# Joints, openings and one moved pair per chunk in a fused FFN, Mamba, FFN kernel

**Trace summary.** One profiled execution on the slowest core, in us unless ns is written; L12 is line 12 of the kernel. 1 busy time (PEld: TensorE's weight loads), 2 busy tenths in 40 slices (PEclk: granted clock), 3 DMA queues, 4 the chain that ended last, 5 costly groups with the idle time before them and its releaser, 6 DMA issues. The chain is left out here.

```text
span 977.5 us, 12715 instructions
## 1 busy us (share of the span) xinstructions
PE 817.1 (84%) x4296; PEld 566.4 (58%) x4296; DVE 719.5 (74%) x1298; ACT 424.0 (43%) x1018; POOL 674.5 (69%) x450
## 2 busy tenths in 40 slices
PE   2997878968799788878977799677798859998898
PEld 2664755647676555755655566465465536675575
DVE  5772518986789997879989899887499988953212
ACT  5421463436664443666444344566444434420100
POOL 3220019998789998969998899996599997930000
PEclk9998888979899987979998999898899989999799
DMA  9996320105210234410114301131201430014000
GB/s 305 332 273 208 87 71 18 44 0 162 56 44 1 66 97 130 119 65 1 44 62 144 94 4 44 27 95 54 86 1 44 122 115 1 1 44 108 1 1 22
DMA packets 45377, 78.02 MB, mean 80 GB/s; under 512 B 4448, under 2 KB 19040, under 8 KB 45312
## 3 DMA queue, kind: packets, MB, share of 16 engines
q1 hardware_dynamic: 40704, 60.43, 20.6%
q10 hardware_dynamic: 4608, 16.78, 5.1%
HBM read 72.87 MB, written 4.33 MB: 79 GB/s over the span
## 5 line engine op out<-in xcount | busy, mean ns | idle before, releaser
L404 POOL TENSOR_TENSOR scanbuf<-u,scanbuf 128x1024 f32<-128x1024 f32 x128 | 301.7, 2357 | 48.0 <-DVE st L836 26.3
L557 ACT ACTIVATE dA<-delta,a_sb 128x256 f32<-128x256 f32 x512 | 222.2, 469 | 231.9 <-DVE st L836 228.8
L1124 PE MATMUL acc<-wd,hT_f 128*128 128x512 f32 x448 | 223.1, 627 | 24.2 <-DVE hT_f L922 20.8
L1110 PE MATMUL gu<-xT_f,wg 128*128 128x256 f16 x1344 | 177.8, 286 | 37.3 <-DVE xT_f L813 25.0
L1110 PEld LDWEIGHTS gu<-xT_f,wg 128*128 128x128 f16 x1344 | 135.5, 102 | 111.4 <-issue 66.0
L836 DVE TENSOR_TENSOR_SCAN st<-dA,carry,scanbuf 128x256 f32<-128x256 f32 x256 | 175.9, 742 | 24.2 <-POOL scanbuf L404 14.4
L836 DVE TENSOR_TENSOR_SCAN st<-dA,scanbuf 128x256 f32<-128x256 f32 x256 | 160.5, 681 | 35.7 <-POOL scanbuf L404 17.5
L415 POOL TENSOR_TENSOR scanbuf<-scanbuf 128x512 f32<-128x512 f32 x128 | 162.4, 1269 | 17.5 <-DVE scanbuf L849 17.5
L1110 PE MATMUL gu<-xT_f,wu 128*128 128x256 f16 x1344 | 173.6, 281 | 0.0
L422 POOL TENSOR_TENSOR y<-y,scanbuf 128x512 f32<-128x512 f32 x128 | 162.5, 1269 | 10.9
L849 DVE TENSOR_TENSOR scanbuf<-st,scanbuf 128x1024 f32<-128x1024 f32 x128 | 156.7, 1224 | 5.1
(11 more groups left out here) (83 smaller groups left out, 653.4 us busy)
## 6 DMA issues: line engine op xcount, KB each, us to landing
stream<-in_wstream SPq DMA_DIRECT2D x96, 256.0 KB, 2.7
scanbuf<-bc_scratch ACTq DMA_DIRECT2D x32, 512.0 KB, 4.9
stream<-diag_scratch SPq DMA_DIRECT2D x24, 256.0 KB, 2.7
scanbuf<-in_gate_q SPq DMA_DIRECT2D x6, 512.0 KB, 5.6
scanbuf<-in_gate_s SPq DMA_DIRECT2D x6, 512.0 KB, 6.8
scanbuf<-in_up_q SPq DMA_DIRECT2D x6, 512.0 KB, 7.3
scanbuf<-in_up_s SPq DMA_DIRECT2D x6, 512.0 KB, 8.4
y<-in_down_q SPq DMA_DIRECT2D x12, 256.0 KB, 4.4
```

The source lines that it names most:

```text
L404: nc.gpsimd.tensor_tensor(wbuf[:, 2 * h:2 * h + 2, :, :], u2[:, c % 2, 2 * jj:2 * jj + 2, :].unsqueeze(2).to_broadcast([P, 2, QN, T]), bcr ...
L557: ins = nc.scalar.activation(dA[s][:, i, :], delta2[:, c % 2, 2 * jj + s, :], ACT.Exp, scale=a_sb[:, p, 2 * jj + s, QN * h + i:QN * h + i ...
L1110: ins = nc.tensor.matmul(gu[s][:, which, :], w[:, a, k, bass.ds(it * 256 + s * P, P)], xT16[:, b, k, :], start=(k == 0 and a == b), stop=( ...
L1124: ins = nc.tensor.matmul(acc[tt][:, :], hT[:, s, tt * P:(tt + 1) * P], tile(wd, it * 2 + s), start=starts, stop=ends)
```

**Old kernel.**

| what | value |
|---|---|
| median of 3 runs | 981.48 us (981.12 to 984.94) |
| the profiled execution's own time | 979.29 us |
| its span in the trace | 977.5 us |
| PE (TensorE matmul) busy | 817.1 us (84%) |
| DVE (VectorE) busy | 719.5 us (74%) |
| POOL (GpSimd) busy | 674.5 us (69%) |
| ACT (ScalarE) busy | 424.0 us (43%) |
| POOL: inputs of the scan, L404, x128 | 301.7 us, 2357 ns each |
| POOL: two sums of a duo, L415 and L422, x128 each | 162.4 and 162.5 us, 1269 ns each |
| DVE: scans, L836, x512 | 175.9 and 160.5 us, 742 and 681 ns each |
| DVE: times C, L849, x128 | 156.7 us, 1224 ns each |

**Task.**

```python
x = x + 0.5 * ffn(layernorm(x), gate_q, gate_s, up_q, up_s, down_q, down_s)   # I = 1792, int4 weights with scales
x = x + mamba(layernorm(x), ...)                                            # D = 1024, N = 16, K = 4, R = 32
x = x + 0.5 * ffn(layernorm(x), gate_q, gate_s, up_q, up_s, down_q, down_s)

def ffn(x):   return (silu(x @ Wg.T) * (x @ Wu.T)) @ Wd.T

def mamba(x):
    u, gate = split(x @ W_in.T)
    u = silu(causal_conv(u, conv_w) + conv_b)
    dt, B, C = split(u @ Wx.T, [R, R + N])
    dt, B, C = rmsnorm(dt), rmsnorm(B), rmsnorm(C)
    delta = softplus(dt @ Wdt.T + dt_bias)
    # scan over tokens, for each of 1024 channels and 16 states
    state = exp(delta_t * A) * state + (delta_t * u_t) * B_t
    y_t = sum_n(state * C_t) + u_t * D
    return (y * silu(gate)) @ W_out.T
```

**Change tried.** Six things are changed.

- Heads: in the openings of chunks 0 and 3 all eight delta matmuls go one after the other to PSUM that the scan doesn't use then (`dt_idle`), all eight softplus follow behind the first FFN tile, and the loads of B and C (`load_bc`) are issued behind them. Where they were four and four, around the second tile.
- B and C of the other two chunks are loaded behind the first four softplus.
- Joints into a stage whose norm isn't prepared: VectorE makes that norm right behind the update of x, ahead of the last 2 or 3 pieces of the last duo (`kept`).
- Joints out of `("g", 0)` and `("g", 1)`: TensorE transposes the next stage's input ahead of the last output slice, and the norm is made at tile 3, not at tile 0.
- Behind the tiles of a Mamba stage VectorE reduces the squares first and scans two pieces of a duo while GpSimd takes the root; ScalarE copies the transposes between the two decays of that duo. In prepared FFN stages `x_low` comes behind two pieces, not four.
- `PLAN`: one duo more at tile 6 of `("m", 1)` and `("m", 2)`, one less in `(1, 2)` and `(2, 0)`.

```diff
-EARLY = [n for n in PREPARED if n[0] == "g"]
+EARLY = [b for a, b in NEXT.items() if a[0] != "m"]
...
-    ("m", 1): (1, [1, 1, 1, 1, 1, 1, 0, 0], [1, 1]),
-    (1, 2): (0, [0, 1, 1, 1, 1, 1, 1, 1, 1, 1, 1, 1, 1, 1]),
+    ("m", 1): (1, [1, 1, 1, 1, 1, 1, 1, 0], [1, 1]),
+    (1, 2): (0, [0, 1, 1, 1, 1, 1, 1, 1, 1, 1, 1, 1, 0, 1]),
...
-    ("m", 2): (1, [1, 1, 1, 1, 1, 1, 0, 0], [1, 1]),
-    (2, 0): (0, [0, 2, 1, 1, 1, 1, 1, 1, 1, 1, 1, 1, 1, 1]),
+    ("m", 2): (1, [1, 1, 1, 1, 1, 1, 1, 0], [1, 1]),
+    (2, 0): (0, [0, 1, 1, 1, 1, 1, 1, 1, 1, 1, 1, 1, 1, 1]),
...
+NORM_OUT = 3
...
+def alone(c):
+    return "head" in [OPENS[stage] for stage in TAIL if TAIL[stage] == c]
...
+        dt_idle = [[a[:, s, :] for s in range(2)] for a in (dA[0], dA[1], st[:, 0, :, :], st[:, 1, :, :])]
...
# ScalarE, decay
-                    act.wait_ge(mx_s, DT * c + 2 * jj + 2)
+                    act.wait_ge(mx_s, DT * (c + 1) if alone(c) else DT * c + 2 * jj + 2)
# ScalarE, mamba
-                    duos(behind[0])
+                    decay(0)
+                    transposed(nxt)
+                    decay(1)
...
-                transposed(nxt)
                 if not by_pe(c):
+                    transposed(nxt)
# ScalarE, finish_mamba
-                for j in range(4 * half, 4 * half + 4):
+                for j in range(0, DT if half == 0 else 0) if alone(c) else range(4 * half, 4 * half + 4):
                     act.wait_ge(wdt_s, DT * c + j // 2 * 2 + 2)
-                    nc.scalar.activation(delta2[:, c % 2, j, :], dt_p[j // 2][j % 2], ACT.Softplus, ...)
-                if half:
+                    nc.scalar.activation(delta2[:, c % 2, j, :], (dt_idle if alone(c) else dt_p)[j // 2][j % 2], ACT.Softplus, ...)
+                if half == 0:
                     stored[0] += 1
                     load_bc()
# VectorE, ffn
-                if (layer, c) not in PREPARED:
+                if f == 0:
                     norm((layer, c))
                 if (layer, c) not in TAIL:
-                    parts(min(DUO * before, 2 * QN))
+                    ahead = min(DUO * before, QN if (layer, c) in PREPARED else 2 * QN)
+                    parts(ahead)
                     x_low(layer, c)
-                    parts(max(DUO * before - 2 * QN, 0))
+                    parts(DUO * before - ahead)
...
-                    parts(max(DUO * tiles[n] - 1, 0))
+                    rest = max(DUO * tiles[n] - 1, 0)
+                    kept = min(rest, 2) if n == IT - 1 else 0
+                    parts(rest - kept)
+                    return kept
...
                 add_acc(layer, c, 0.5 / (SH * SW))
+                if behind((layer, c)) and behind((layer, c)) not in PREPARED:
+                    norm(behind((layer, c)))
+                if f:
+                    parts(kept)
# VectorE, mamba
-                parts(min(tail, 2))
                 dve.wait_ge(sq_s, TT + c)
...
-                parts(min(max(tail - 2, 0), 2))
+                parts(min(tail, 2))
                 x_low(*nxt)
-                parts(max(tail - 4, 0))
+                parts(max(tail - 2, 0))
# VectorE, out
-                    duos(tiles[n])
-                    if n == 0 and nxt:
+                    kept = min(DUO * tiles[n], 3) if n == DT - 1 else 0
+                    parts(DUO * tiles[n] - kept)
+                    if n == NORM_OUT and nxt:
                         norm(nxt)
                 add_acc("g", c, 1.0)
+                if behind(("g", c)) not in PREPARED:
+                    norm(behind(("g", c)))
+                parts(kept)
# TensorE, deltas
-                for j in range(4 * half, 4 * half + 4):
-                    if half:
+                idle = alone(c)
+                if idle and half == 0 and c:
+                    pe.wait_ge(z_s, PER_CHUNK * c)
+                    pe.wait_ge(carry_s, carried(c))
+                for j in range(0, DT if half == 0 else 0) if idle else range(4 * half, 4 * half + 4):
+                    if half and not idle:
                         pe.wait_ge(mx_s, DT * c + (j - 4) // 2 * 2 + 2)
# TensorE, out
+                        if j == DT - 1 and ready:
+                            transposes(nxt)
```

More of the change, by code:

```diff
@@ L96 @@
 NORM_AT = DT - 3
+NORM_OUT = 3
 OPENS = {stage: "head" if STARTS[stage] == PER_CHUNK * c else "tiles" for stage, c in TAIL.items()}
 for stage in STAGES:
+    if stage[0] == "m" and stage[1]:
+        assert PLAN[stage][2] == [1, 1]
     if stage[0] == "g":
@@ L494, in out @@
                 for n in range(DT):
-                    duos(tiles[n], {0: nxt, DT - 1: late}.get(n))
+                    duos(tiles[n], {NORM_OUT: nxt, DT - 1: late}.get(n))
             schedule(ffn, mamba, out)
@@ L753, in finish_mamba @@
                     nc.scalar.activation(ssmT[:], acc[0][0:SSM, 0:T], ACT.Copy).then_inc(ssmT_s, 1)
-                for j in range(4 * half, 4 * half + 4):
+                for j in range(0, DT if half == 0 else 0) if alone(c) else range(4 * half, 4 * half + 4):
                     act.wait_ge(wdt_s, DT * c + j // 2 * 2 + 2)
-                    nc.scalar.activation(delta2[:, c % 2, j, :], dt_p[j // 2][j % 2], ACT.Softplus, bias=dtb_sb[:, j:j + 1]).then_inc(mx_s, 1)
-                if half:
+                    nc.scalar.activation(delta2[:, c % 2, j, :], (dt_idle if alone(c) else dt_p)[j // 2][j % 2], ACT.Softplus, bias=dtb_sb[:, j:j + 1]).then_inc(mx_s, 1)
+                if half == 0:
                     stored[0] += 1
@@ L776, in out @@
                     duos(tiles[n])
-                    if n == 1 and nxt:
+                    if n == NORM_OUT + 1 and nxt:
                         normed(nxt)
@@ L957, in ffn @@
                     for n in range(IT):
-                        half(n)
+                        kept = half(n)
                         if n == 0 and nxt:
@@ L961, in ffn @@
                 add_acc(layer, c, 0.5 / (SH * SW))
+                if behind((layer, c)) and behind((layer, c)) not in PREPARED:
+                    norm(behind((layer, c)))
+                if f:
+                    parts(kept)
             def mamba(c, nxt):
                 before, tiles, behind = PLAN["m", c]
-                if ("m", c) not in PREPARED:
-                    norm(("m", c))
                 u = u2[:, c % 2, :, :]
@@ L1037, in out @@
                 before, tiles = PLAN["g", c]
-                if ("g", c) not in PREPARED:
-                    norm(("g", c))
                 y = y2[:, c % 2, :, :]
@@ L1090, in acc_free @@
                 earlier = [s[1] for s in STAGES[:m] if s[0] == "m"]
-                if earlier:
+                if earlier and TAIL.get((kind, c)) == earlier[-1] and alone(earlier[-1]):
+                    pe.wait_ge(ssmT_s, earlier[-1] + 1)
+                elif earlier:
                     pe.wait_ge(mx_s, DT * (earlier[-1] + 1))
@@ L1095, in ffn @@
                 f = ffn_index(layer, c)
-                if (layer, c) not in TAIL:
+                if (layer, c) not in TAIL and (layer, c) not in EARLY:
                     transposes((layer, c))
@@ L1170, in ffn @@
                     down(last, 0, None)
-                if behind((layer, c)) in EARLY:
-                    transposes(behind((layer, c)))
+                if nxt in EARLY:
+                    transposes(nxt)
                 down(last, 1, 2 * last + 2)
@@ L1180, in mamba @@
             def mamba(c, nxt):
-                transposes(("m", c))
+                if ("m", c) not in EARLY:
+                    transposes(("m", c))
                 pe.wait_ge(xhi_s, TT * (STAGES.index(("m", c)) + 1))
@@ L1240, in deltas @@
                     pe.wait_ge(ssmT_s, c + 1)
-                for j in range(4 * half, 4 * half + 4):
-                    if half:
+                idle = alone(c)
[4 more added lines that the diff above has]
+                    if half and not idle:
                         pe.wait_ge(mx_s, DT * c + (j - 4) // 2 * 2 + 2)
-                    nc.tensor.matmul(dt_p[j // 2][j % 2], wdt_sb[:, j * P:(j + 1) * P], ssmT[0:R, :], start=True, stop=True).then_inc(wdt_s, 1)
+                    nc.tensor.matmul((dt_idle if idle else dt_p)[j // 2][j % 2], wdt_sb[:, j * P:(j + 1) * P], ssmT[0:R, :], start=True, stop=True).then_inc(wdt_s, 1)
             def out(c, nxt):
@@ L1248, in out @@
                     transposes(("g", c))
+                ready = nxt in PREPARED
                 pe.wait_ge(xhi_s, TT * (STAGES.index(("g", c)) + 1))
```

**Outcome.** Slower: a run takes 0.56% more time than it did.

The changed kernel took 987.48 us (median of 10 runs, 983.86 to 991.29) against 981.73 us before (978.24 to 984.94): the ratio is 1.0056, with a 95% interval of 1.0032 to 1.0080. It is slower by about 0.6%. The profiled execution had a span of 982.2 us, against 977.5 us before. The kernel before was run again beside the experiments: 982.98 us (median of 18 runs) beside the first four, 983.82 us (8 runs) beside the last two, and every ratio goes by the runs of its own batch, so that medians of two batches can be compared to about 2 us only. Of the first batch one more run, with 1026.22 us at a granted clock of 0.81, was in a slower state of the chip and is left out.

What follows compares the result with a forecast made beforehand. GpSimd was taken to set the pace, so only its idle time could be won: openings 8, chunk 2's Mamba joint 3, other joints 6, root wait 3, less 2 for further waits: 981.5 - 18 = 963.5 us, range 954 to 973.

Steps and rivals of the forecast that it cites:

- What bounds the kernel: From first duo to last: GpSimd sets the pace, 19.69 of 20 us busy; its three waits total 61.6 us.
- The joints: Between stages: 3 us off the 5.02 us wait into chunk 2's Mamba stage, about 6 us over four others.
- The early transposes into chunk 2's Mamba stage: Into chunk 2's Mamba stage: the 5.02 us wait loses 3 us, with transposes and copies ahead of it.
- The openings: Chunks 3 and 0: earlier B and C requests give 4 to 5 us and 3 to 4 us, together 8 us.
- The root wait and the moved duos: Root wait, 13.6 us in four places: two 0.7 us scans off in three, moved duo fills part; 3 us.
- The rival that a duo at tile 6 holds up the delta chain: Both Mamba stages: the duo delays projection and delta chain by 4.9 us each; 983 us; chance of slower 0.03.
- Its way to a slower kernel: Duos at tile 6 cost 2 x 4.9 us, joints only shift waits to VectorE, openings give 8 us; chance 0.03.

**Why the prediction was wrong.**

The forecast was 963.5 us, 18 us faster; the kernel took 987.48 us against 981.73 us, 0.56% slower (0.32 to 0.80%). The main cause is one part of the change: at the end of a stage VectorE held back the last three pieces of a duo (gate stages: two of its four scans and the product with C) or the last two (FFN stages: one scan and the product) until x had been updated. With those pieces scanned ahead of the update again, and all else as changed, the kernel took 960.83 us instead of 987.48 us, a ratio of 0.9783 (0.9730 to 0.9836) to the kernel before, against 1.0056 (1.0032 to 1.0080).

- **What bounds the kernel.** It was said that GpSimd sets the pace from the first duo to the last, and that only its idle time can be won. That held, also for the loss: its wait for VectorE's scans was 26.3 us before, 44.3 us changed, 36.5 us with the gate stages' pieces back, and 19.0 us with all of them back, while the times were 981.7, 987.5, 977.5 and 960.8 us. That what is won or lost there reaches the end one for one held too: GpSimd's last input began at 854.01 us before, 858.53 us changed and 836.14 us with no pieces kept, and from there to the end it was 123.5, 123.7 and 123.7 us.
- **The joints: the step that failed.** It was forecast that the other joints give 1 to 2 us each, about 6 us in all. No price was put on the kept pieces, as if the scans could go behind the update for nothing. But the update waits for TensorE's last slice. In chunk 0's gate stage VectorE was done with y at 361.7 us, scanned two pieces until 363.0, idled 4.83 us, updated x at 367.84 and only then went on with the duo at 369.05. Before, the whole duo lay in that gap and the update came behind it with no wait. So the pieces bought no earlier update or norm there, and GpSimd waited 6.24 us for them. Restoring the gate stages' duo alone gave 10.0 us (977.49 us); restoring the FFN stages' too gave 16.7 us more. The gain forecast at the joints was there once the pieces were restored: GpSimd's wait for the scans was then 19.0 us, 7.3 us below the kernel before, where the forecast took 3 + 6 = 9 us off.
- **What hangs on a late scan.** The forecast looked at VectorE and GpSimd only. On ScalarE the next decay waits for the scan, and the copies of the transposes, which TensorE waits for, are behind that decay. Into chunk 0's gate stage TensorE waited 3.36 us for those copies with the FFN pieces kept, and 0.93 us without. With the copies moved ahead of the decays in gate stages, the FFN pieces still kept, the kernel took 973.78 us instead of 977.49 us; no more, since TensorE then waited 4.17 us for VectorE's y in the same stage. At the end of chunk 0's gate stage in the changed kernel the transposes were ready at 366.09 us and the copies ran at 374.09 us, behind four decays of which the first had waited 6.55 us and the third 1.93 us for scans. The Trainium skill (PSUM — Partial Sum Buffer, Engine vs sequencer instructions) states that ScalarE, VectorE and GpSimd queues are strictly first in, first out; the trace agrees, with these 8.0 us between the transposes and their copies.
- **The early transposes into chunk 2's Mamba stage.** GpSimd's wait early in that stage was to lose 3 us of 5.02 us. In the changed kernel it was 4.42 us, beside the 6.24 us just ahead of it, and with no pieces kept it was 2.69 us, and nothing ahead: 2.3 us won. The transposes were early, but their copies stood behind the decays even then (ready at 364.83 us, copied at 370.04 us).
- **The openings: 8 us forecast, 3 to 4 us found.** From the last duo of chunk 2 to the first of chunk 3 the change took 26.3 us down to 23.7 us in the profiles, and over all profiled kernels from about 25.2 us (three with the old opening) to 23.7 us (five with the new). The request for B and C was to go out 4 us behind the first delta matmul and went out 6.95 us behind it. The forecast used 1.99 us for a batch of four tiles; the two batches took 3.44 and 3.62 us, at a granted clock of 0.53. The new PSUM tiles belong to the scan, so TensorE also had to wait 2.48 us for the last duo's state ahead of them. For chunk 0 the first duo ended at 158.0 to 161.5 us in three kernels with the old opening and at 155.7 to 159.2 us in five with the new: 2 us in the mean, not 3 to 4.
- **The root wait and the moved duos: 3 us forecast, more found.** The forecast took two scans of about 0.7 us out of the root wait in three places and a part for the moved duo, and wrote 3 us, though the scans alone make 4.2 us. GpSimd's wait for the root fell from 13.6 to 4.6 us, so 9.0 us. With the duo at tile 6 of two Mamba stages put back into the FFN stages behind, the changed kernel took 994.66 us against 987.48 us, and the wait for the root was 7.8 us; the intervals of the two ratios overlap (1.0056 to 1.0170 and 1.0032 to 1.0080), so the duo's gain is likely, and its size is open. The rival that a duo at tile 6 holds up the delta chain, at 4.9 us each, fell with this run.
- **The range and the chances.** The forecast gave 954 to 973 us and a chance of 0.88 to faster. Its way to a slower kernel, 983 us, was the price on the moved duos that didn't come true; it also let the joints only shift waits to VectorE, which is near to what happened, but with no gain lost and no pieces named. That 983 us lies near the measured time is luck. So is in part that 963.5 us lies near the 960.83 us with no pieces kept, as the openings gave less than the sum had and the root wait more.

Open: alone on the kernel before, the kept pieces cost 0.74% (gate stages) and 0.64% (FFN stages); together inside the change 2.7%. No run separates what nearly doubles it. The lower granted clock behind TensorE's longer waits may be a part; but with the FFN stages' pieces alone in the kernel before it is there as well (0.90 from 342 to 352 us, behind the same wait of 3.36 us), so it isn't shown to be the difference.

**What to carry to other kernels.**

Before holding back work on an engine so that a later step comes sooner, look in the trace at what that step waits for. If another engine's result comes last, the held work was filling a gap, and it will now lie behind the gap; keep it ahead. Then follow everything that waits for the held work on every in-order engine: here one late scan held up GpSimd's next input, a decay, the copies behind the decay, and TensorE.

When a change has many parts, price each one, also those that look like pure order. Here the other parts together gave 2.2%, and two reorderings took 2.7% back.

**What the runs showed of the hardware.**

TensorE's clock turned waits into longer matmuls. Into chunk 0's gate stage, with the FFN stages' pieces kept, TensorE was busy 0.14 of 3 us (331 to 334) and then had a granted clock of 0.50 from 336 to 338 us and 0.83 over 10 us; with no pieces kept the wait was 0.93 us and the clock stayed 1.00, and 34 matmul records were busy 9.14 and 8.03 us. In chunk 3's opening of the changed kernel, behind two short transposes and a wait of 2.48 us, it was 0.53 over 6.9 us:

```profile
680.50:687.40 6.90, 6.82 (x17) 4.93 (x18) 2.43 (x10) 2.52 (x6) 3.73 (x3) 0.53 0.00 0
```

and in the kernel before 1.00 over the first batch:

```profile
680.40:682.50 2.10, 2.02 (x9) 1.51 (x10) 2.03 (x7) 2.07 (x4) 2.02 (x2) 1.00 0.06 16
```

That is nearly the lower of the two levels, 1.2 GHz, against 2.4 GHz, and it is what made the batch of delta matmuls 3.44 us instead of 1.99 us. The Trainium skill (TensorE: Matmul & The Clock Gate, What's actually happening) states that the clock depends on how busy the array has been recently; the rows agree, with 0.14 of 3 us busy ahead of the fall to 0.50. The kernel before had such stretches in this opening as well (0.50 from 674 to 679 us and again from 684 to 685 us), but both of its batches, at 680.48 and 686.79 us, fell outside them and took 1.99 us. So for work that is moved on TensorE, the price depends on where it lands: here 1.99 us or 3.44 us for the same batch.

A change of ScalarE's table took 1.28 us at each load in all kernels. The changed kernel makes two loads fewer for softplus (six for eight) and two fewer back for the decays, as the openings of chunks 0 and 3 compute all eight tiles at once. In chunk 3's opening before, a load ran from 680.44 us and the softplus behind it began at 681.74 us.
